# Causal and head attention on one core: norm steps, transposes, products and value tiles in another order

## The chip, the cores and the metric

The kernel runs on one NeuronCore of a Trainium2 chip, as one program with its engines' streams written out by hand: TensorE (PE), VectorE (DVE), ScalarE (ACT), GpSimd (POOL) and SyncE (SP), which wait for each other on semaphores. The metric is the device time of one execution, in microseconds (us).

## The reference

Two batches of 1024 image tokens and 128 text tokens (64 features each, float32) go through five stages, each added to the running state `h` of 2 x 1152 x 64:

```python
h = tok_ref(x)                          # gated attention: (gamma * q k^T) v, then PReLU
h = concatenate([h, txt_ref(x_txt)])    # polynomial embedding of 128 text tokens
h = h + attn_ref(_layernorm(h))         # causal stage: masked scores, softmax over the queries (axis=1), times v
h = h + ffn_ref(_layernorm(h))          # experts' stage: two layers, per group of 36 tokens a routed matrix
h = h + attn2_ref(_layernorm(h))        # head attention: 8 heads, sigmoid(8 q k^T) v, output, relu
h = h + moe_ref(_layernorm(h))          # 8 experts, the top 2 of each token
```

In `attn_ref` the softmax runs over the queries, for each key, and keeps only queries that come before the key; a tile of 128 keys thus needs the scores of the 128-query tiles up to its own. The text's tile is the last, so it needs all nine, and so does the first, whose first key has no query before it.

## The kernel before

Tokens lie in 18 tiles of 128, nine to a batch (`J = 9`, eight of image and one of text). A norm (`norm_step`, L372) is five VectorE steps over a part of the tiles: 0 the sum (L379), 1 the centring (L382), 2 the squares (L386, in the causal stage done by ScalarE at L405), 3 the sum of squares and the variance (L389, L391), 4 the scaling (L398), which waits for GpSimd's power of -0.5 (`rstd`, L332). Scaled tokens are transposed by TensorE into PSUM in groups of 4, 4 and 1 tiles (`transpose_group`, L428; the banks come from `tr_bank`) and copied into `x_t` (`copy_group`, L443).

**Causal stage.** 18 steps, one for each tile of keys, in the order of `C_ORDER`. Step n: TensorE's scores (`c_scores`, L653) into one of two pairs of banks, VectorE's maximum (L1189), ScalarE's exponential with the sum of the row (L1499), VectorE's reciprocal and the scaling of the tile's values (`c_scale_v`, L1158), TensorE's product into the banks 6 and 7 (`c_pv`, L701). Scores are issued two steps ahead and wait for the exponential two steps back. At the change of batch (n = 9) VectorE adds the first batch's result to `h` (`c_add`, L1173), and the second batch's first product waits for that. The text tile's queries have a product of their own in bank 5 (`c_text`, L685), added at L1184. Between the steps the second batch's norm, transposes, keys (`c_project`, L628, copied at L1143) and values (`c_values`, L637, copied at L1481) are made, and at the end the first norm of the experts' stage. GpSimd adds the experts' output bias to `h` ahead of time (`d_bias_out`, L338).

**Experts' stage.** `d_input` makes the hidden layer of a batch; then come 16 chunks of 288 tokens (`d_chunk`, L765), each read back by VectorE (`d_sum`, L1217) and passed through Relu by ScalarE (L1519). `D_NORM`, `D_TR_AT` and `D_IN_AT` say after which chunk the second batch's norm steps, transposes and input stand. Three `d_output` (L792) give the result, added in three parts (L1227); after each part follows a norm for head attention.

**Head attention.** 216 steps (`STEPS`) in six windows of 36 (`WIN`). Step n: scores (`scores`, L850), ScalarE's Tanh (`weights`, L1534), product (`pv`, L865). A `unit` (L818) makes the four queries' factors of nine steps; `values(t)` (L828) makes a tile's values for all heads, copied by VectorE for odd t and by ScalarE for even t. The first batch's nine tiles stand ahead of the first step, in three pairs of banks; the second batch's are spread over window 0 (`V_AT`), in the two side banks. `value_sum` (L837) needs the tokens' sum (L1280). ScalarE's table for Gelu is loaded at L1527, between the copies of transposed tokens and those of values.

The loop that issues the causal stage on TensorE stands at L724:

## Time and profile before

| what | us |
|---|---|
| median of 3 runs | 489.95 |
| lowest and highest | 488.07, 490.42 |
| the profiled execution | 488.15 |
| its span, first to last instruction | 486.0 |
| TensorE busy | 447.4 (92%) |
| ScalarE busy | 245.3 (50%) |
| VectorE busy | 202.5 (42%) |
| GpSimd busy | 49.6 (10%) |

All times in the rows below are counted from the start of the span. The clock column is the TensorE clock that was granted, as a share of full speed: 1.00 is 2.4 GHz, 0.50 is 1.2 GHz. A matmul of 32-bit floats shows as two records in the trace, so a count there is twice that of the program.

### The profile page before, as it was taken

Reading aid. Unit: us, or ns where it says so; the run is one execution under the profiler, and the core shown is the slowest. Engines: PE = TensorE matmul, PEld = TensorE weight load, DVE = VectorE, ACT = ScalarE, POOL = GpSimd, SP = SyncE. Lnnn points to the kernel's source line nnn. Section 1 sums busy time; section 2 is a strip of 40 time slices with the busy share of each in tenths; the row PEclk is TensorE's granted clock in tenths of the full one; section 3 lists DMA queues with packets and bytes.
Section 4 is the critical chain, followed back from the end, with each engine's and each line's share of the span. In section 5 each row is a group of like instructions: output and inputs, shape, how many; then the busy total and the mean of one; then the engine's idle time right before and its main releaser. Section 6 shows DMA issues by size and latency. Waiting matters only on the chain.

```text
span 486.0 us, 16283 instructions
## 1 busy us (share of the span) xinstructions
PE 447.4 (92%) x7230; PEld 279.0 (57%) x7230; DVE 202.5 (42%) x418; ACT 245.3 (50%) x357; POOL 49.6 (10%) x49
## 2 busy tenths in 40 slices
PE   5999697797969999999999999999999999999962
PEld 2445475675845555646765676556654766567632
DVE  3676856853664322123242306122612233231556
ACT  2223453433235555656656575557565665566540
POOL 2001300201110000013001300031001300130010
PEclk9999899999969999999999999999999999999996
DMA  7933333300010000000000000000000000000000
GB/s 275 319 109 104 105 101 101 101 14 1 3 48 1 3 1 1 2 3 1 1 11 1 1 4 9 3 1 1 3 9 2 3 1 11 2 1 1 11 1 9
DMA packets 14725, 16.84 MB, mean 35 GB/s; under 512 B 4098, under 2 KB 12866, under 8 KB 14658
## 3 DMA queue, kind: packets, MB, share of 16 engines
q1 hardware_dynamic: 14594, 15.82, 10.4%
q8 instruction: 57, 0.93, 0.8%
q14 instruction: 10, 0.08, 0.1%
q0 software_dynamic: 64, 0.00, 0.0%
HBM read 15.22 MB, written 0.59 MB: 33 GB/s over the span
## 4 chain that ended last, share of the span: by engine, by line
PE 77%; issue 9%; DVE 8%; POOL 2%; ACT 2%; DMA 1%; ACTq 0%; SPq 0%; DVEq 0%; POOLq 0%
PE ps L862 26%; PE ps L881 25%; PE ps L535 3%; PE ps L519 2%; PE ps L670 2%; PE ps L834 2%; PE ps L717 2%; PE ps L434 2%; PE ps L825 2%; PE ps L788 2%; PE ps L931 1%; POOL stat L332 1%; PE ps L918 1%; DVE small L1189 1%; DVE xs L398 1%
## 5 line engine op out<-in xcount | busy, mean ns | idle before, releaser
L1540 ACT ACTIVATE big<-ps 128x768 f32<-128x768 f32 x216 | 175.0, 811 | 120.8 <-PE ps L862 119.5
L862 PE MATMUL ps<-big,x_t 64*64 64x384 f32 x1728 | 187.0, 485 | 0.2 <-DVE mid L1262 0.2
L881 PE MATMUL ps<-big,mid 64*64 64x384 f32 x1728 | 185.7, 482 | 0.0
L881 PEld LDWEIGHTS ps<-big,mid 64*64 64x64 f32 x1728 | 82.2, 133 | 57.1 <-issue 22.4
L862 PEld LDWEIGHTS ps<-big,x_t 64*64 64x64 f32 x1728 | 76.8, 133 | 41.9 <-issue 13.7
L332 POOL TENSOR_TENSOR stat<-stat 128x3 f32<-128x3 f32 (+2 forms) x13 | 16.3, 1256 | 383.0 <-DVE stat L391 383.0
L1256 DVE COPY big<-ps 128x384 f32<-128x384 f32 x24 | 13.4, 557 | 93.2 <-PE ps L825 93.2
L1499 ACT ACTIVATE mid<-ps,small 128x1152 f32<-128x1152 f32 (+7 forms) x18 | 16.0, 890 | 20.5 <-DVE small L1189 18.3
L368 POOL TENSOR_TENSOR big<-small,big 128x24 f32<-128x24 f32 x5 | 20.8, 4165 | 28.4 <-DVE big L1315 28.4
L670 PE MATMUL ps<-front,x_t 64*64 64x512 f32 (+6 forms) x160 | 17.2, 495 | 6.0 <-ACT mid L1499 5.3
L1079 DVE TENSOR_TENSOR front<-ps,mid 128x1024 f32<-128x1024 f32 x16 | 19.5, 1221 | 6.3 <-PE ps L519 6.3
L717 PE MATMUL ps<-mid 64*64 64x64 f32 x816 | 18.7, 225 | 3.5 <-DVE mid L1170 1.7
L1369 DVE TENSOR_REDUCE raw<-big 128x64 f32<-128x576 f32 x18 | 20.8, 1154 | 0.6
L717 PEld LDWEIGHTS ps<-mid 64*64 64x64 f32 x816 | 17.6, 137 | 6.0 <-issue 3.4
L1353 DVE TENSOR_TENSOR big<-ps,big 128x512 f32<-128x512 f32 x18 | 12.4, 690 | 17.7 <-PE ps L931 17.7
L788 PEld LDWEIGHTS ps<-mid,big 128*64 128x64 f32 x512 | 18.0, 138 | 2.8
L535 PE MATMUL ps<-front,big 64*64 64x512 f32 x128 | 18.3, 599 | 1.4 <-DVE front L1079 1.4
L1189 DVE TENSOR_REDUCE small<-ps 128x1 f32<-128x1152 f32 (+7 forms) x18 | 16.9, 936 | 5.3 <-PE ps L676 4.4
L398 DVE TENSOR_TENSOR xs<-tmp,stat 128x384 f32<-128x384 f32 (+2 forms) x13 | 14.2, 1097 | 9.6 <-POOL stat L332 9.6
L519 PE MATMUL ps<-front 64*64 64x512 f32 x128 | 17.7, 590 | 0.4 <-DVE front L1059 0.4
L1262 DVE COPY mid<-ps 128x512 f32<-128x512 f32 x13 | 9.0, 690 | 21.9 <-PE ps L834 21.9
L931 PEld LDWEIGHTS ps<-raw,big 64*64 64x64 f32 x576 | 14.0, 148 | 7.1 <-ACT big L1553 3.5
(155 smaller groups left out, 401.1 us busy)
## 6 DMA issues: line engine op xcount, KB each, us to landing
big<-w_route SPq DMA_DIRECT2D x64, 128.0 KB, 2.1
mid<-gamma_t SPq DMA_DIRECT2D x8, 512.0 KB, 7.4
big<-w_factors SPq DMA_DIRECT2D x1, 576.0 KB, 11.3
out<-raw SPq DMA_DIRECT2D x6, 96.0 KB, 1.8
front<-x_stack SPq DMA_DIRECT2D x2, 256.0 KB, 3.8
big<-w_stack SPq DMA_DIRECT2D x1, 292.0 KB, 2.9
plain<-w_plain SPq DMA_DIRECT2D x1, 288.0 KB, 10.3
big<-w_late SPq DMA_DIRECT2D x1, 256.0 KB, 3.1
```

What stands on the lines that cost most here:

```text
L332: pool.tensor_tensor(stat[:, 2, t], stat[:, 1, t], stat[:, 3, t], ALU.pow).then_inc(s(st + "_rstd"), 1)
L368: pool.tensor_tensor(gate[1][:, t, :], base_e.unsqueeze(2).broadcast_to([P, KT, ME]), gate[0][:, t, :], ALU.pow).then_inc(s("f_exp"), 1)
L519: m = pe.matmul(ps[k * D:(k + 1) * D, o:o + BANK], ka[r * D:(r + 1) * D, b, j * P + k * D:j * P + (k + 1) * D], qa[r * D:(r + 1) * D, b, : ...
L535: m = pe.matmul(ps[k * D:(k + 1) * D, o:o + BANK], va[r * D:(r + 1) * D, b, j, :], pa[n % RA][r * D:(r + 1) * D, k * BANK:(k + 1) * BANK], ...
L670: pe.matmul(ps[k * D:(k + 1) * D, o + c0:o + c1], x, gc[b][r * D:(r + 1) * D, c0:c1], start=True, stop=False, skip_group_check=True)
L717: m = pe.matmul(ps[k * D:(k + 1) * D, o:o + D], pc[n % RC][r * D:(r + 1) * D, q * P + k * D:q * P + (k + 1) * D], vs[n % RC][r * D:(r + 1) ...
L788: m = pe.matmul(ps[k * D:(k + 1) * D, d0 + g * GT:d0 + (g + 1) * GT], wr[:, c * DG + g, l, k * D:(k + 1) * D], hid[l][:, o + g * GT:o + (g ...
L862: m = pe.matmul(ps[k * D:(k + 1) * D, o:o + CH], x, g_ring[u % GR][hd * D:(hd + 1) * D, :], start=True, stop=True)
L881: m = pe.matmul(ps[hd * D:(hd + 1) * D, o:o + CH], v, pe_ring[r * D:(r + 1) * D, n % RING, hd, :], start=first, stop=last, skip_group_chec ...
L1189: dve.reduce_max(small[:, n % 2:n % 2 + 1], ps[:, o:o + w], AX_X, negate=True).then_inc(s("c_max"), 1)
L1369: dve.reduce_sum(h[:, n, :], parts[i].rearrange("p e d -> p d e"), AX_X).then_inc(s("h5"), 1)
L1540: act.activation(pe_ring[:, n % RING, :, :], ps[:, o:o + 2 * BANK].rearrange("p (h t) -> p h t", h=2)[:, :, 0:CH], ACT.Tanh, scale=0.5 * f ...
```

## The change

It has five parts. (1) The second batch's norm in the causal stage no longer stands ahead of the first maximum: VectorE does one of its operations after each of the first four maxima, ScalarE's squares come after the second exponential, and the transposes and copies move one or two steps later, in banks 4, 5 and 4. The keys and values of the second batch follow one step later. (2) The second batch's order of tiles is another; its first scores wait for the copies of the keys alone, and those of tile 8, two steps on, for the values; the first batch's result is added one step later, and the second batch's products run two steps behind for two steps, then catch up. The text products go into the score banks. (3) GpSimd makes `plain`'s sum before the second power, and its bias addition waits for the scaling of the norm. (4) In the experts' stage the second batch's norm steps 0 to 3 stand ahead of the first chunk's sum and step 4 after the second; transposes and input are placed two and one chunks earlier. (5) The first three transposes for head attention stand ahead of the last two outputs; the first batch's value tiles are made one a step in the first steps, in the side banks, and the norms of the later parts stand between their copies on VectorE. The Gelu table is loaded at the end of the causal stage.

```diff
-        D_NORM = ((0, 1), (2, 3), (), (4,))
-        D_TR_AT, D_IN_AT = {5: (3, 4), 6: (5,)}, 6
+        D_NORM = ((), (4,))
+        D_TR_AT, D_IN_AT = {3: (3, 4), 4: (5,)}, 5
...
-        V_PAIR = ((0, 1), (2, 3), (4, 5))
         UNIT_AT = (3, 12, 21, 31)
+        UNIT_AT_0 = (5, 14, 23, 32)
+        V_EARLY_AT = (0, 1, 2, 3, 4, 6, 7)
...
-        V_AT = (5, 7, 9, 14, 16, 18, 23, 25, 27)
+        V_AT = (11, 12, 13, 17, 18, 19, 26, 27, 28)
...
-                pool.wait_ge(s("norm_xc"), nth("d", b))
+                pool.wait_ge(s("d_xn"), b + 1)
...
-        C_ORDER = ((7, 8, 6, 0, 5, 4, 3, 2, 1), (8, 7, 0, 6, 5, 4, 3, 2, 1))
+        C_ORDER = ((7, 8, 6, 0, 5, 4, 3, 2, 1), (7, 6, 8, 5, 0, 4, 3, 2, 1))
...
-        C_TEXT_ADD_AT = (J, J + C_ORDER[1].index(0) + 2)
+        C_TEXT_AT = (J - 2, 2 * J - 2)
...
                     pe.wait_ge(s("c_g"), 3 * (b + 1))
+                if n == 0 or (n > J and j == J - 1):
                     pe.wait_ge(s("c_v"), 2 * (b + 1))
...
-                if n == J - 2:
-                    c_text(C_ORDER[0].index(0))
-                if n >= 1:
-                    c_pv(n - 1)
-                if n == 1:
+                if n + 2 in C_TEXT_AT:
+                    c_text(C_TEXT_AT.index(n + 2))
+                if n == J + 3:
+                    c_pv(n - 2)
+                if n >= 1 and n != J + 1:
+                    c_pv(n - 2 if n == J + 2 else n - 1)
+                if n == 3:
                     pe.wait_ge(s("c_xn"), 2)
...
+            pe.wait_ge(s("d_z"), NDS)
+            pe.wait_ge(s("h3"), 1)
+            pe.wait_ge(s("e_xn"), 1)
+            for g in range(3):
+                transpose_group(pe, "e", g)
             d_output(1)
             d_output(2)
...
             unit(0, (6, 7))
-            for t in range(J):
-                if t >= 3:
-                    values_read(t - 3)
-                values(t, V_PAIR[t % 3])
-            values_read(7)
             scores(0)
-            values_read(8)
+            pe.wait_ge(s("h3"), 3)
             scores(1)
-            value_sum(0, side_banks(0)[0])
+            values(0, acc_banks(0))
+            values(1, side_banks(0))
...
+                if i in V_EARLY_AT:
+                    t = 2 + V_EARLY_AT.index(i)
+                    values_read(t - 1)
+                    if i > UNIT_AT_0[0]:
+                        pe.wait_ge(s("e_g"), 2)
+                    values(t, (X, Y))
+                if i == 8:
+                    values_read(J - 1)
                     pe.wait_ge(s("e_xn"), 3)
...
+                if i == 10:
+                    pe.wait_ge(s("e_xt"), 6)
+                    value_sum(0, X)
...
-            dve.wait_ge(s("h1"), 2)
-            norm_step(dve, "c", 1, 0)
-            norm_step(dve, "c", 1, 1)
...
                 if n == 0:
-                    norm_step(dve, "c", 1, 3)
+                    dve.wait_ge(s("h1"), 2)
+                    norm_step(dve, "c", 1, 0)
                 if n >= 1:
                     c_scale_v(n - 1)
                 if n == 1:
+                    norm_step(dve, "c", 1, 1)
+                if n == 2:
+                    norm_step(dve, "c", 1, 3)
+                if n == 3:
                     norm_step(dve, "c", 1, 4)
...
-                if n == J + 1:
+                if n == J + 2:
                     c_add(0)
...
             c_add(1)
+            dve.wait_ge(s("h2"), 2)
+            for i in range(4):
+                norm_step(dve, "d", 1, i)
...
+            act.activation(small[:, 8:9], stat[:, 3, 0:1], ACT.Gelu).then_inc(s("f_table"), 1)
             transposes_act(act, "d", 0)
...
                 weights(n)
+                if n == 0:
+                    copy_even(0, acc_banks(0))
+                if n in (1, 3, 5):
+                    copy_even(n + 1, side_banks(0))
```

How the engines' order changes at three places. In the rows each operation has its line, so L1189 of before is L1198 of the change, L379 is L380, L398 is L399, and so on by the same few lines.

VectorE at the start of the causal stage, from the addition that ends the stage ahead; before:

```order
L1085 SCALAR_TENSOR_TENSOR raw<-raw,small 128x512
L379 TENSOR_REDUCE stat<-raw 128x9
L382 SCALAR_TENSOR_TENSOR tmp<-stat,raw 128x576
L1189 TENSOR_REDUCE small<-ps 128x1
L389 TENSOR_REDUCE stat<-tmp 128x9
```

and with the change:

```order
L1095 SCALAR_TENSOR_TENSOR raw<-raw,small 128x512
L1198 TENSOR_REDUCE small<-ps 128x1
L380 TENSOR_REDUCE stat<-raw 128x9
L1198 TENSOR_REDUCE small<-ps 128x1
L1170 RECIPROCAL small<-small 128x1
L1177 TENSOR_SCALAR mid<-front,small 128x64
L383 SCALAR_TENSOR_TENSOR tmp<-stat,raw 128x576
```

The first maximum (`small<-ps`) moved ahead of the norm's sum and centring.

TensorE in the experts' stage (L784 and L788 are a chunk, L434 transposes, L761 the input of the second batch); before, from the sixth chunk:

```order
L784 MATMUL ps<-mid,plain 64x288 x2
L788 MATMUL ps<-mid,big 64x36 x16
L434 MATMUL ps<-plain,xs 128x128 x8
L784 MATMUL ps<-mid,plain 64x288 x2
L788 MATMUL ps<-mid,big 64x36 x16
L434 MATMUL ps<-plain,xs 128x128
L761 MATMUL ps<-x_t,w_cd 64x384 x6
```

and with the change, from the fourth chunk:

```order
L782 MATMUL ps<-mid,plain 64x288 x2
L786 MATMUL ps<-mid,big 64x36 x16
L435 MATMUL ps<-plain,xs 128x128 x8
L782 MATMUL ps<-mid,plain 64x288 x2
L786 MATMUL ps<-mid,big 64x36 x16
L435 MATMUL ps<-plain,xs 128x128
L782 MATMUL ps<-mid,plain 64x288 x2
L786 MATMUL ps<-mid,big 64x36 x16
L759 MATMUL ps<-x_t,w_cd 64x384 x6
```

The transposes stand two chunks earlier, and a chunk stands between the last of them and the input.

TensorE from the last output to the second step of head attention (L799 outputs, L825 unit, L834 value tiles, L842 value sum, L862 scores, L881 products); before:

```order
L799 MATMUL ps<-plain,mid 64x64 x18
L434 MATMUL ps<-plain,xs 128x128 x9
L825 MATMUL ps<-x_t,raw 64x192 x4
L834 MATMUL ps<-raw,x_t 64x256 x36
L862 MATMUL ps<-big,x_t 64x384 x8
L842 MATMUL ps<-small,raw 64x1 x8
L862 MATMUL ps<-big,x_t 64x384 x4
```

and with the change:

```order
L435 MATMUL ps<-plain,xs 128x128 x9
L797 MATMUL ps<-plain,mid 64x64 x18
L828 MATMUL ps<-x_t,raw 64x192 x4
L868 MATMUL ps<-big,x_t 64x384 x8
L837 MATMUL ps<-raw,x_t 64x256 x8
L868 MATMUL ps<-big,x_t 64x384 x4
L887 MATMUL ps<-big,mid 64x384 x4
L837 MATMUL ps<-raw,x_t 64x256 x4
```

The transposes come ahead of the outputs, and seven of the nine value tiles (four matmuls each) stand behind steps.

## Rows read from the trace of the kernel before

**Rows 1.** The page: share of busy time, and the granted clock in 40 slices.
```profile
PE 447.4 (92%) x7230; PEld 279.0 (57%) x7230; DVE 202.5 (42%) x418; ACT 245.3 (50%) x357; POOL 49.6 (10%) x49
...
PEclk9999899999969999999999999999999999999996
```

**Rows 2.** Stages: us, busy PE, PEld, DVE, ACT, POOL (counts); clock, DMA share, GB/s.
```profile
48.60:99.90 51.30, 41.77 (x1168) 30.89 (x1161) 36.11 (x75) 22.25 (x47) 6.92 (x5) 0.93 0.35 99
99.90:132.90 33.00, 28.81 (x651) 23.18 (x645) 17.51 (x29) 10.38 (x23) 4.99 (x3) 1.00 0.01 3
132.90:150.80 17.90, 12.41 (x160) 8.40 (x161) 10.39 (x21) 7.44 (x14) 2.17 (x2) 0.71 0.10 33
150.80:204.30 53.50, 53.50 (x709) 28.87 (x710) 12.95 (x21) 29.16 (x37) 0.00 (x0) 1.00 0.01 2
```

**Rows 3.** Timeline, causal stage: start, length (us), engine, line, operation [idle before <-releaser].
```profile
50.51 0.75 DVE L379 TENSOR_REDUCE stat<-raw 128x9 f32<-128x576 f32 x1
...
51.97 1.22 DVE L1189 TENSOR_REDUCE small<-ps 128x1 f32<-128x1024 f32 x1
...
56.71 1.95 PE L670 MATMUL ps<-front,x_t 64*64 64x512 f32 x12 [0.17 <-ACT mid L1499]
...
61.78 1.23 ACT L1499 ACTIVATE mid<-ps,small 128x1152 f32<-128x1152 f32 x1
...
77.64 1.29 PE L670 MATMUL ps<-front,x_t 64*64 64x512 f32 x12
```

**Rows 4.** Half-microsecond windows at the clock's changes, columns as in rows 2.
```profile
54.50:55.00 0.50, 0.50 (x4) 0.18 (x8) 0.50 (x1) 0.00 (x0) 0.50 (x1) 0.67 0.02 8
...
58.00:58.50 0.50, 0.50 (x10) 0.22 (x5) 0.50 (x2) 0.00 (x0) 0.00 (x0) 0.92 0.05 16
...
95.50:96.00 0.50, 0.04 (x4) 0.05 (x4) 0.46 (x4) 0.43 (x1) 0.00 (x0) 0.62 0.11 35
...
136.50:137.00 0.50, 0.00 (x0) 0.00 (x0) 0.47 (x2) 0.00 (x0) 0.00 (x0) 0.58 0.00 0
...
146.50:147.00 0.50, 0.50 (x12) 0.37 (x8) 0.19 (x1) 0.15 (x1) 0.00 (x0) 0.68 0.00 0
```

**Rows 5.** Timeline around the change of batch.
```profile
73.35 1.29 PE L670 MATMUL ps<-front,x_t 64*64 64x512 f32 x12 [0.53 <-ACT front L1481]
...
75.33 0.47 ACT L1499 ACTIVATE mid<-ps,small 128x256 f32<-128x256 f32 x1 [2.09 <-PE ps L697]
...
80.33 1.42 DVE L1179 TENSOR_TENSOR raw<-ps,raw 128x512 f32<-128x512 f32 x2 [1.44 <-PE ps L717]
...
81.89 1.16 PE L717 MATMUL ps<-mid 64*64 64x64 f32 x64 [0.73 <-DVE raw L1179]
...
83.17 1.22 ACT L1499 ACTIVATE mid<-ps,small 128x1152 f32<-128x1152 f32 x1 [3.40 <-DVE small L1189]
```

**Rows 6.** Timeline, L398 beside GpSimd's addition and alone.
```profile
92.46 1.40 POOL L341 TENSOR_TENSOR raw<-raw,plain 128x576 f32<-128x576 f32 x1
...
92.53 2.55 DVE L398 TENSOR_TENSOR xs<-tmp,stat 128x1152 f32<-128x1152 f32 x1 [0.97 <-POOL stat L332]
...
131.90 1.36 DVE L398 TENSOR_TENSOR xs<-tmp,stat 128x1152 f32<-128x1152 f32 x1 [1.37 <-POOL stat L332]
```

**Rows 7.** Timeline of TensorE in the experts' stage.
```profile
112.60 1.09 PE L434 MATMUL ps<-plain,xs 128*128 128x128 f32 x8 [1.41 <-DVE xs L398]
...
116.42 0.88 PE L761 MATMUL ps<-x_t,w_cd 64*64 64x384 f32 x8 [0.93 <-ACT x_t L446]
```

**Rows 8.** Timeline on the way into head attention and in its first window.
```profile
141.48 1.28 ACT L1527 ACT_TABLE_LOAD   x1
...
150.78 0.88 PE L862 MATMUL ps<-big,x_t 64*64 64x384 f32 x8
...
160.50 0.61 PE L834 MATMUL ps<-raw,x_t 64*64 64x256 f32 x8
...
160.93 0.82 PE L862 MATMUL ps<-big,x_t 64*64 64x384 f32 x8
```

More of the change, by code:

```diff
@@ L334, in _ @@
             pool.wait_ge(s("expo"), 1)
[L335 to L342 removed]
+            rstd("c", 0)
             pool.wait_ge(s("plain_rest_in"), 16)
@@ L418, in tr_bank @@
             if st == "c":
-                return (4, 5, 4, 5, 5, 5)[n]
+                return (4, 5, 4, 4, 5, 4)[n]
             if st == "d" and n < 3:
@@ L708, in c_pv @@
                     pe.wait_ge(s("h2"), 1)
-                if b and j == 0:
-                    c_text(n)
                 for q in c_queries(j):
@@ L933, in second_layer @@
                 m.then_inc(s("f_y"), 1)
-            pe.wait_ge(s("e_xn"), 1)
-            pe.wait_ge(s("h3"), 3)
-            for g in range(3):
-                transpose_group(pe, "e", g)
             pe.wait_ge(s("merged"), 2)
@@ L1369, in add_parts, with copy_early @@
                 dve.reduce_sum(h[:, n, :], parts[i].rearrange("p e d -> p d e"), AX_X).then_inc(s("h5"), 1)
+            def copy_early(t):
+                copy_values(t, side_banks(0), s("e_v_odd"))
             copy_unit(0)
-            sum_tokens(0)
-            for t in range(1, J, 2):
-                copy_values(t, V_PAIR[t % 3], s("e_v_odd"))
-            copy_value_sum(0, side_banks(0)[0])
+            copy_early(1)
+            dve.wait_ge(s("h3"), 3)
+            norm_first(dve, "e", 1)
+            copy_early(3)
+            norm_first(dve, "e", 2)
+            copy_early(5)
+            copy_unit(1)
             norm_second(dve, "e", 1)
+            copy_early(7)
+            copy_early(8)
             norm_second(dve, "e", 2)
@@ L1379, in _ @@
                 copy_transposed(g)
[L1380 to L1388 removed]
+            sum_tokens(0)
+            copy_value_sum(0, side_banks(0)[0])
+            sum_tokens(1)
+            for m in range(PAIRS - 1):
+                for t in range(J + 3 * m, J + 3 * m + 3):
+                    copy_values(t, side_banks(0), s("e_v_late"))
+                if m == PAIRS - 2:
+                    copy_value_sum(1, side_banks(0)[0])
+                copy_unit(m + 2)
             for f in range(K - 1):
@@ L1487, in _ @@
             signs(1)
-            norm_act(act, 1)
             for n, (b, j) in enumerate(CSTEP):
@@ L1526, in _, with copy_even @@
                 copy_group(act, "e", g)
-            act.activation(small[:, 8:9], stat[:, 3, 0:1], ACT.Gelu).then_inc(s("f_table"), 1)
-            for t in range(0, J, 2):
-                o = V_PAIR[t % 3][0] * BANK
+            def copy_even(t, banks):
+                o = banks[0] * BANK
                 act.wait_ge(s("e_v"), t + 1)
```

97 lines of the change are left out of this document (44 added, 53 removed).

## Prediction

> **What bounds the kernel now.** I read the page first, then the busy time by stage, then each stage's timeline. TensorE is busy 92% of the span, and its granted clock is in its low tenths in three places only [rows 1]. The table by stage says what each can give [rows 2]: in the causal stage (48.6 to 99.9 us) TensorE works 41.8 of 51.3 us, in the experts' stage (99.9 to 132.9) 28.8 of 33.0, and on the way into head attention (132.9 to 150.8) 12.4 of 17.9, most of that at half clock (mean 0.71). From 150.8 on it is busy without a gap, at full clock: there only TensorE work added or removed counts. So the change can gain at most what TensorE idles, or works slowly, between 48.6 and 150.8.
>
> **The causal stage.** (a) Its start. VectorE runs the second batch's norm sum and centring before the first maximum, which begins at 51.97, though TensorE finished the first step's scores by 49.9. The change puts them behind it, one a step; the maximum begins where the sum began, at 50.51: 1.46 us sooner for it, and for the exponential and the third step's scores that wait on it [rows 3]. In the trace TensorE idles from 50.9 to 54.5 and its clock is halved in the half microsecond at 54.5, until 58.0 [rows 4]. With the change 0.85 us of scores falls into that stretch and the next scores come at 55.2, so it stays nearly idle; I leave the half clock where it is. The text step's scores, 2.05 us at full clock (from 77.64 to the product that follows at 79.69), would then run from 55.2 to 58.7 against 56.71 to 59.4: 0.8 us. Their exponential gains more: it waited behind ScalarE's copy of transposed tokens and began at 61.78; the copy now comes after it, and it begins when its maximum (1.35 us) ends, about 60.15. I take **1.6 us**. Bounds: 0.8, if only the scores' end counts; 3.0, if the clock doesn't fall at all.
> (b) Up to the second batch's first scores. Before, they waited for both copies of the second batch's values, began at 73.35, and the exponential in front waited 2.09 us for the text product behind them [rows 5]. Now they wait for the keys' copies only (the values are needed two steps on), and the text product goes into the next score bank two steps sooner. Counting on from (a), scores of 0.3 to 0.7 us and products of 0.4 to 1.16 us [rows 3, 5], TensorE reaches them at 70.9: 2.5 in all, so **0.9 us** more. Bounds 0 to 1.5. The two transposes put side by side stay behind the norm's scaling and are hidden under products.
> (c) Change of batch. VectorE waited 1.44 us for the first batch's last product, queued behind two sets of scores, before adding it; the next maximum stood behind that, and ScalarE idled 3.40 us [rows 5]. Now the addition comes a step later, when its product is long done, and the new batch's first product waits two steps; the two that pile up (1.16 us each) run under exponentials. The 1.44 us goes; what is late next is the exponential of the widest step (1152 columns), since TensorE has no product left to put ahead of the scores behind it. **1.4 us**; bounds 0, if that new gap takes it all, and 2.
> (d) The scaling of the norm for the experts (L398) takes 2.55 us beside GpSimd's 1.40 us addition, and 1.36 us where GpSimd rests [rows 6]. The addition now waits for the scaling. In the causal stage every maximum behind it waits, so **1.2 us**. The added wait holds on GpSimd only the next norm's power, which is asked for microseconds later. What the addition meets now is a 128x64 scaling of values (0.25 us); the trace never shows these two together. Bounds 0 and 0.8 us (what is left of the addition then); I charge **0.3**.
> The Trainium skill, SBUF — State Buffer, section "Who interferes with whom", says a GpSimd operation and a VectorE one that needs both ports exclude each other for the whole instruction; the trace agrees for L398 (1.36 becomes 2.55). By the same rule a scaling in a two-port mode would be shut out too, which speaks against this change: with it the charge would be 0.8, the sum 0.5 higher.
> (e) The tail. Before, the last products and nine transposes ran at half clock from 95.5 on, which costs about 1.6 us [rows 4]. Now the ScalarE table load (1.28 us, and 0.2 for its activation) stands between the last exponential and the copies TensorE waits for [rows 8]; where it stood it was hidden. I set the two against each other: **0**. Bounds: 1.6 lost if the clock falls again, 0.3 won.
> Causal stage: 1.6 + 0.9 + 1.4 + 1.2 - 0.3 + 0 = **4.8 us**.
>
> **The experts' stage.** TensorE stands 1.41 us for the second batch's scaled tokens after six chunks, and 0.93 us for the copy of the ninth tile after the seventh [rows 7]. The change does four norm operations before the first chunk is read back and the scaling right after the second, so its result is due near the end of the fourth chunk, where the transposes now stand; the ninth tile's copy gets a whole chunk (1.42 us) of cover. Both waits go: **2.3 us**. The first chunk's sum is held back by about 0.6 us, which nobody waits for until the fifth chunk. Bounds 1.4 (one wait returns) and 2.9. The expert weights' DMAs are not moved past anything: SP issues the last of them before 96, and the late ones are first read in the tenth chunk, near 112.
>
> **Into head attention.** Before, from the last chunk's end (132.9) to the third step's scores (150.78) it is 17.9 us [rows 8]: both outputs, 3.3 us idle while VectorE norms two parts, nine transposes, one unit and nine value tiles, from 136.5 to 146.8 at half clock [rows 4], each tile waiting for copies. With the change, counted from the same end: 1.2 us (VectorE's last sums, which free the transposes), 1.2 for nine transposes, 1.25 for the outputs, 0.4 for the unit, 0.9 until it is copied, 1.3 for two steps' scores, 0.85 for two value tiles: 7.1 us to the third step's scores. Still to do then: seven tiles at 0.43 us (L834 at 160.50, next scores at 160.93 [rows 8]), 3.0 us; the value sum 0.5; about 0.5 of new wait, as its token sum (1.34 us on VectorE) is asked for right behind the last transposes; and 0.25 of small waits that the old steps had fall away. 7.1 + 3.0 + 0.5 + 0.5 - 0.25 = 10.85, so **7.0 us**. The copies of seven tiles are covered if they finish within 1.29 us, the step that follows: 0.69 us each on VectorE, 0.58 on ScalarE; VectorE's norm of 2.4 us stands ahead of the second odd copy and ends just before it is due. ScalarE has 0.9 us free per step. Bounds: 3.5, if the clock falls here all the same, and 8.
>
> **Sum.** 4.8 + 2.3 + 7.0 = 14.1. The profiled execution took 488.15 us (span 486.0), which gives 474.0; the median shown is 1.8 above it (489.95), and against that it is **475.9 us**, which I forecast.
>
> **The rivals.**
> *TensorE bounds the causal steps.* It was already busy 41.8 of 51.3 us there; if the wait that (c) removes comes back as the gap before the text step's scores, and (b) is product time, 2.3 us is lost: 478.2. For it: with no product between, TensorE must idle through an exponential of 1.2 us. Against: ScalarE's 3.40 us gap hangs on VectorE alone [rows 5].
> *The clock falls at the entry of head attention anyway.* There are two idle pieces left, 1.2 and 0.9 us. Against it: 2.5 us of work lies between them, where before the fall at 136.5 TensorE had done only the outputs since the last chunk, and at 111.2 to 112.6 it idled 1.41 us [rows 7] with no fall near. If it falls, the loss is half of the 3.3 us that the first fall lasted, up to half of the 10.2 of the last: 1.7 to 5, middle 3.3: 479.2.
> *GpSimd's addition shuts out what now follows it.* As L398 was held for most of the addition's 1.40 us [rows 6], the scaling of values would be held to its end (0.8 us instead of my 0.3), and in the experts' stage the two sums behind the scaling, and with them the ninth tile's transpose, by 0.8: 0.5 + 0.8 more, 477.2. The rule of the Trainium skill's page SBUF — State Buffer is this rival's. Against: the sums there read one operand from PSUM.
> *Slower: the clock falls there and stays.* Before, it stayed down for 10 us while TensorE was almost fully busy. If it did so through the first nine steps, now 1.72 us each with their value tiles, they would cost 15.5 us more, the entry 2.5: 493.9. It decides only if those steps have waits of their own, so copies would have to come late by more than the 0.5 us of slack each has. Against: at 146.8 it came back as soon as the tiles ran without gaps.
> *Nothing left of it:* the causal terms return as TensorE gaps, and the last fall returns whole: near 488.
>
> **Chances.** Forecast 0.58 (own range 472.5 to 478.0), TensorE-bound causal steps 0.20, fall at the entry 0.12, addition 0.05, nothing 0.02, slower 0.03. The range holds the forecast and the next three and leaves out the last two and the outer edges: 472.0 to 481.0. A measurement here tells about 0.5% (2.4 us) from no change; faster by more 0.95, within 0.02, slower 0.03.
>
> **What would show it.** Right: the first maximum about 50.5 and the experts' first chunk near 97.7; L398 (now L399) about 1.4 us in all its wide uses; no TensorE wait on it in the experts' stage; clock 1.0 from 133 to 150 less the shift, and the third step's scores 7 us after the last chunk. Wrong: a clock row of 0.5 there; ScalarE or VectorE as releaser of the first window's TensorE waits by more than 1 us in sum; a TensorE gap over 2.5 us at the change of batch; a first window whose end has not moved by 14 us.

## The result, and the profile after

| | before | changed |
|---|---|---|
| median of the comparison | 489.01 us | 474.76 us |
| lowest and highest | 488.04, 490.42 | 474.04, 475.39 |
| the profiled execution, and its span | 488.15, 486.0 | 474.22, 472.1 |
| mean granted clock of its span | 0.974 | 0.990 |

The ratio is 0.9706, 95% interval 0.9671 to 0.9741: 14.3 us less by the medians, against a forecast of 14.1 less, or 475.9, which was counted from the 489.95 of the first table. Measured twice more beside the experiments, the changed kernel took 475.88 and 475.83 us.

The page of the changed kernel, lines as in [rows 1]:

```profile
PE   5999798799899999999999999999999999999961
...
PEclk9999999999999999999999999999999999999996
```

TensorE's clock is up in every slice but the last. To see where the 13.9 us of the spans went, both traces are cut at the same events: the start of the gated addition (L1085 before, L1095 now) that opens the causal stage, the first chunk, the last chunk's end, the third step's scores. The fourth column is a second profiled execution of the same changed kernel, of which more below.

| stretch, us | before | changed | changed, second profile | predicted |
|---|---|---|---|---|
| up to the gated addition | 49.72 | 50.21 | 50.12 | 0 |
| causal stage, to the first chunk | 52.77 | 47.05 | 48.67 | -4.8 |
| experts' stage, to the last chunk's end | 30.38 | 28.09 | 28.09 | -2.3 |
| to the third step's scores | 17.91 | 6.95 | 6.95 | -10.8 |
| from there to the end | 335.22 | 339.80 | 339.77 | +3.8 |
| span | 486.0 | 472.1 | 473.6 | -14.1 |

Windows of the changed kernel (columns as in [rows 2]): the causal stage, the experts' stage, the way into head attention. TensorE now works 27.3 of 28.1 us in the second, and the clock is 1.00 in all three.

```profile
50.21:97.26 47.05, 37.81 (x1160) 28.75 (x1151) 36.02 (x77) 24.19 (x50) 5.02 (x3) 1.00 0.36 103
97.26:125.35 28.09, 27.30 (x633) 22.55 (x633) 14.43 (x26) 8.76 (x20) 5.03 (x3) 1.00 0.03 8
125.35:132.30 6.95, 5.09 (x85) 3.58 (x89) 2.47 (x6) 3.05 (x7) 0.00 (x0) 1.00 0.24 76
```

Timeline of the changed kernel, causal stage (columns as in [rows 3]):

```profile
50.88 1.22 DVE L1198 TENSOR_REDUCE small<-ps 128x1 f32<-128x1024 f32 x1
...
53.38 0.98 PE L672 MATMUL ps<-front,x_t 64*64 64x448 f32 x8 [2.02 <-ACT mid L1514]
...
59.24 1.22 ACT L1514 ACTIVATE mid<-ps,small 128x1152 f32<-128x1152 f32 x1 [2.06 <-DVE small L1198]
...
70.54 1.09 PE L672 MATMUL ps<-front,x_t 64*64 64x512 f32 x8 [0.41 <-DVE front L1153]
...
78.84 1.29 PE L672 MATMUL ps<-front,x_t 64*64 64x512 f32 x12 [1.69 <-ACT mid L1514]
...
87.70 0.54 PE L672 MATMUL ps<-front,x_t 64*64 64x192 f32 x4 [1.33 <-issue]
...
87.97 1.36 DVE L399 TENSOR_TENSOR xs<-tmp,stat 128x1152 f32<-128x1152 f32 x1 [0.95 <-POOL stat L333]
...
89.41 1.41 POOL L346 TENSOR_TENSOR raw<-raw,plain 128x576 f32<-128x576 f32 x1 [1.47 <-DVE xs L399]
...
90.03 0.84 DVE L1177 TENSOR_SCALAR mid<-front,small 128x64 f32<-128x64 f32 x1
...
91.70 0.80 PE L712 MATMUL ps<-mid 64*64 64x64 f32 x36 [0.93 <-issue]
```

The first maximum starts where VectorE's addition ends; the third 1152-column exponential starts 9.03 us after the addition began, before it was 12.06 [rows 3]. L399 takes 1.36 us instead of 2.55 [rows 6]; GpSimd's addition starts behind it, and the scaling of values that meets it takes 0.84 us and ends at 90.87, when the addition ends (90.82). By the Trainium skill's page SBUF — State Buffer ("Who interferes with whom") one of the two is held for the other's whole instruction, and the trace agrees. Two TensorE gaps without a releaser, 1.33 and 0.93 us, stand near the end; the kernel before had two there as well, 0.30 and 0.75 us.

Timeline of the changed kernel's TensorE into head attention and in its first steps; before in [rows 8]:

```profile
126.53 1.20 PE L435 MATMUL ps<-plain,xs 128*128 128x128 f32 x9 [1.18 <-DVE mid L1232]
127.66 1.27 PE L797 MATMUL ps<-plain,mid 128*64 128x64 f32 x36
128.86 0.56 PE L828 MATMUL ps<-x_t,raw 64*64 64x192 f32 x8
130.10 1.52 PE L868 MATMUL ps<-big,x_t 64*64 64x384 f32 x16 [0.68 <-DVE big L1264]
131.44 1.04 PE L837 MATMUL ps<-raw,x_t 64*64 64x256 f32 x16
132.30 0.83 PE L868 MATMUL ps<-big,x_t 64*64 64x384 f32 x8
...
145.37 0.88 PE L887 MATMUL ps<-big,mid 64*64 64x384 f32 x8 [0.26 <-DVE mid L1270]
...
147.58 0.88 PE L887 MATMUL ps<-big,mid 64*64 64x384 f32 x8 [0.26 <-DVE mid L1270]
...
152.92 0.57 PE L845 MATMUL ps<-small,raw 64*64 64x1 f32 x14 [0.28 <-DVE small L1288]
```

Two products, those of tiles 7 and 8, wait for the copies of values made just ahead of them. The 37th step starts at 188.35 us, 13.5 us sooner than before (201.86); from there to the last step nothing changed.

### The profile page after: what moved, and what is told of

It reads as the page before. It is cut to its first block, busy times and chain, and to the rows that moved or that the text cites. A ratio compares the mean times of both kernels' runs of the same rounds, so it can differ in the third digit from the quotient of the medians.

```text
span 472.1 us, 16282 instructions
## 1 busy us (share of the span) xinstructions
PE 439.5 (93%) x7230; PEld 279.9 (59%) x7230; DVE 200.9 (43%) x419; ACT 243.5 (52%) x356; POOL 48.6 (10%) x49
## 4 chain that ended last, share of the span: by engine, by line
PE 76%; issue 10%; DVE 8%; ACT 2%; POOL 2%; DMA 1%; ACTq 0%; SPq 0%; DVEq 0%; POOLq 0%
PE ps L868 27%; PE ps L887 26%; PE ps L536 3%; PE ps L786 3%; PE ps L520 2%; PE ps L837 2%; PE ps L782 2%; PE ps L828 1%; DVE small L1198 1%; PE ps L937 1%; PE ps L435 1%; PE ps L672 1%; PE ps L924 1%; POOL stat L333 1%; POOL big L369 1%
## 5 line engine op out<-in xcount | busy, mean ns | idle before, releaser
L887 PEld LDWEIGHTS ps<-big,mid 64*64 64x64 f32 x1728 | 84.7, 133 | 55.6 <-issue 17.6
L868 PEld LDWEIGHTS ps<-big,x_t 64*64 64x64 f32 x1728 | 79.2, 133 | 38.5 <-issue 9.0
L1361 DVE TENSOR_TENSOR big<-ps,big 128x512 f32<-128x512 f32 x18 | 12.4, 691 | 17.3 <-PE ps L937 17.3
L712 PE MATMUL ps<-mid 64*64 64x64 f32 x816 | 17.7, 221 | 1.0 <-issue 0.9
L1198 DVE TENSOR_REDUCE small<-ps 128x1 f32<-128x1152 f32 (+7 forms) x18 | 16.9, 937 | 3.5 <-PE ps L678 3.0
L786 PE MATMUL ps<-mid,big 128*64 128x36 f32 x512 | 17.4, 224 | 0.0
L1540 ACT ACTIVATE mid<-mid 128x288 f32<-128x288 f32 x16 | 6.9, 443 | 19.7 <-DVE mid L1232 19.7
```

What stands on the lines that cost most here:

```text
L712: m = pe.matmul(ps[k * D:(k + 1) * D, o:o + D], pc[n % RC][r * D:(r + 1) * D, q * P + k * D:q * P + (k + 1) * D], vs[n % RC][r * D:(r + 1) ...
L786: m = pe.matmul(ps[k * D:(k + 1) * D, d0 + g * GT:d0 + (g + 1) * GT], wr[:, c * DG + g, l, k * D:(k + 1) * D], hid[l][:, o + g * GT:o + (g ...
L868: m = pe.matmul(ps[k * D:(k + 1) * D, o:o + CH], x, g_ring[u % GR][hd * D:(hd + 1) * D, :], start=True, stop=True)
L887: m = pe.matmul(ps[hd * D:(hd + 1) * D, o:o + CH], v, pe_ring[r * D:(r + 1) * D, n % RING, hd, :], start=first, stop=last, skip_group_chec ...
L1198: dve.reduce_max(small[:, n % 2:n % 2 + 1], ps[:, o:o + w], AX_X, negate=True).then_inc(s("c_max"), 1)
```

## Experiments

### The three parts, each alone

Kernel before plus one part at a time: the causal parts (1) to (3); (4) alone; (5) alone.

> The kernel before with parts (1) to (3) alone; the Gelu table is still loaded on the way into head attention. Theory A, that the three stages' gains stand apart and add up: of the 13.9 us that the two spans differ by, 5.7 arose in the causal stage, so the time falls by 5.5 to 6.1 us against the kernel before, the granted clock shows no half-clock stretch between 50 and 60 us and still one at the entry of head attention. Rival B, that the clock stays up early only because the whole program is denser: the half clock near 55 us returns and the gain is 4 us or less. In both, L399's wide use in the causal stage takes 1.36 us, and the scaling of values beside GpSimd's addition 0.8 us.

> The kernel before with the experts' part (4) alone. Theory A: both waits (1.41 us on the scaled tokens, 0.93 on the ninth tile's copy) go, 2.3 us less. GpSimd's addition for the second batch now starts beside the scaling right after the second chunk, which then takes 2.5 instead of 1.36 us, but nobody waits for it before the fourth chunk, so it costs nothing here. Rival B: this scaling at 2.5 us holds the sums behind it and the chunks wait: 1.2 us or less is gained.

> The kernel before with part (5) alone, the Gelu table still loaded ahead of the first Tanh. Theory A, gains add up: 6.0 us less, no half clock between 133 and 150 us, third step's scores 7 us after the last chunk's end, and TensorE waits of 0.4 us each for the copies of tiles 7 and 8. The table load stands where ScalarE idled 2.57 us, so it costs nothing. Rival B, that the load is late for the first Tanh: 1 us less gain, and an idle TensorE ahead of the third step's scores. Rival C, that the clock falls here without the other parts: 2 to 4 us less gain.

| | ratio to before (95%) | us less, medians | causal stage | experts' stage | entry | rest |
|---|---|---|---|---|---|---|
| causal alone | 0.9885 (0.9838 to 0.9933) | 3.9 | -6.0 | +3.6 | +0.3 | 0.0 |
| experts' alone | 0.9979 (0.9949 to 1.001) | 0.2 | -0.5 | -1.1 | -0.7 | -0.4 |
| entry alone | 0.9870 (0.9814 to 0.9925) | 5.5 | +0.6 | 0.0 | -11.0 | +4.9 |

(The last four columns compare each profile with that of before.) The medians' gains add up to 9.6 us, not 14: theory A, that they add up, fell, and the profiles show two reasons. A median of these kernels mixes executions in which the clock fell at different places: the ten with the experts' part alone lie between 485.45 and 490.04 us with mean clocks from 0.967 to 0.980, and the profiled one (485.68) is among the fastest, so its columns show 2.5 us less where the median shows 0.2.

First, the clock. With the causal part alone its own stage gained 6.0 us (5.7 expected), though half clock did return, from 53.5 to 57 us, as that run's rival B had it; its table load for Gelu stands outside the stage, which is worth about 1 us, as shown under Three mends. But the clock, which had not fallen there before, also fell in the experts' stage and stayed down 10.2 us, which made that stage 3.6 us longer; the fastest of the four executions (482.89, mean clock 0.980 against 0.967 of the profiled one) gained 5.8. Windows of that kernel there and at the entry:

```profile
112.00:121.00 9.00, 9.00 (x116) 6.81 (x114) 1.39 (x3) 1.47 (x3) 0.00 (x0) 0.50 0.01 2
136.00:144.00 8.00, 6.37 (x53) 4.71 (x57) 4.74 (x11) 4.00 (x7) 2.17 (x2) 0.50 0.22 70
```

Just ahead of it, in that kernel, TensorE had waited 0.93 and 0.76 us at the second batch's input; the first of these is what part (4) removes. That these waits brought the fall is not shown: the entry alone has the same two, and its clock stayed up there.

Second, a part that needs another. With the experts' part alone a wait stayed. Its TensorE timeline:

```profile
109.22 1.09 PE L434 MATMUL ps<-plain,xs 128*128 128x128 f32 x8 [1.16 <-DVE xs L398]
```

The scaling now runs earlier, beside GpSimd's addition, and takes 2.55 us; I had expected that nobody waits for it. The stage gained 1.1 us, not 2.3, the size that rival B gave, but by another path: not the chunks waited, the transposes did. The entry alone did all of its own (6.95 us to the third step's scores); the Gelu table, still loaded there, cost nothing.

### The value tiles in pairs again

The changed kernel with all nine tiles ahead of the first step; only the transposes stay ahead of the outputs.

```diff
-            scores(0)
-            pe.wait_ge(s("h3"), 3)
-            scores(1)
-            values(0, acc_banks(0))
-            values(1, side_banks(0))
+            for t in range(J):
+                if t >= 3:
+                    values_read(t - 3)
+                if t == 2:
+                    pe.wait_ge(s("h3"), 3)
+                values(t, V_PAIR[t % 3])
```

> The changed kernel, but with all nine value tiles of the first batch ahead of the first step in three pairs of banks, and the norms of the later parts before their copies, as before; only the three transposes stay ahead of the outputs. It splits the 6.0 us of the head-attention part. Theory A, spreading the tiles over the steps is most of it (TensorE waits for VectorE's norms and copies otherwise): third step's scores 13.5 to 15.5 us after the last chunk's end against 6.95, and 3 to 4.5 us of the 6.0 lost. Rival B, moving the transposes was most of it (the 3.31 us wait and the half clock that followed): 2 us or less lost against the changed kernel.

480.57 us, ratio 0.9809 (0.9768 to 0.9849); the third step's scores came 17.01 us after the last chunk's end, later than either side of the expectation. Theory A held: 10.06 of the 10.96 us gained at the entry are the spreading (the norms on VectorE went back with the tiles, so it is both together). Behind the entry this kernel is 4.99 us shorter, as the tiles no longer stand there, so what the spreading is worth in the end is 5.1 us, a little above the 3 to 4.5 of theory A. TensorE's timeline of this kernel:

```profile
133.71 1.09 PE L836 MATMUL ps<-raw,x_t 64*64 64x256 f32 x16 [1.86 <-DVE raw L1232]
137.79 3.95 PE L836 MATMUL ps<-raw,x_t 64*64 64x256 f32 x40 [2.98 <-DVE mid L1265]
```

With the tiles in pairs TensorE stands 1.86 us for the second output's addition (which follows a norm on VectorE) and 2.98 us for the first odd copy, behind the other norm and the token sum; in the second wait the clock fell for 3.4 us. Spread out, the same norms stand between copies and steps cover them.

### The clock's fall at the start of the causal stage

The changed kernel itself, again; and with the norm's sum and centring put back ahead of the first maximum.

> The changed kernel itself once more, as the measure for the runs beside it, and a second look at its clock. Its first profile showed no half clock before the last 10 us; the kernel with tiles in pairs, which has the same causal stage, showed 3.4 us of it at 55 us. Theory A, that the clean start belongs to the changed kernel: again none, first wide exponential of the second step pair (the third 1152-column row, 9.03 us after the last gated addition began) at 9.0 us. Rival B, that the fall at 55 us comes in some executions of this program and not in others: a fall of 3.4 us and that exponential at 10.4 to 10.8 us; the time 1 to 2 us above 474.2.

```diff
             a_add(1)
+            dve.wait_ge(s("h1"), 2)
+            norm_step(dve, "c", 1, 0)
+            norm_step(dve, "c", 1, 1)
...
-                if n == 0:
-                    dve.wait_ge(s("h1"), 2)
-                    norm_step(dve, "c", 1, 0)
...
-                if n == 1:
-                    norm_step(dve, "c", 1, 1)
```

> The changed kernel with the second batch's norm sum and centring ahead of the first maximum again. Theory A: the first maximum begins 2.25 instead of 0.67 us after the gated addition, and the stage is 1.5 us longer if the clock is the same, 3.0 to 3.4 us if it falls at 55 us in this one and not in the changed kernel. Rival B: only the wait is moved, since TensorE has enough behind it: under 0.7 us.

Rival B held for the clock. In this second execution of the same program it fell at 55 us; a window of it, and its scores and exponential:

```profile
55.50:58.50 3.00, 3.00 (x23) 1.57 (x25) 1.61 (x5) 1.45 (x3) 1.24 (x1) 0.50 0.37 101
```

```profile
55.33 2.40 PE L672 MATMUL ps<-front,x_t 64*64 64x512 f32 x12 [0.84 <-ACT mid L1514]
...
60.77 1.23 ACT L1514 ACTIVATE mid<-ps,small 128x1152 f32<-128x1152 f32 x1 [3.68 <-DVE small L1198]
```

The text step's scores take 2.40 us, 1.29 where the clock stayed up; the exponential behind them starts 10.65 instead of 9.03 us after the addition, and the stage is 1.62 us longer. Over all profiles, variants included: half clock near 55 us in 5 of the 10 that have the new start, in all 4 that have the old (before, experts' alone, entry alone, norm ahead). So few do not settle whether the new start makes the fall rarer.

Norm ahead: 476.89 us, 1.0 above the changed kernel beside it (475.88); both profiles have the fall, and the stage is 49.45 against 48.67 us, 0.78 more. The first maximum does start 2.25 instead of 0.67 us after the addition, but the second exponential only 0.92 later: in the changed kernel the norm's sum stands between the two maxima. Theory A's 1.5 was too much.

A third profile of the changed kernel showed falls of 3.4 us at 54 and at 81 us, span 474.1.

> The changed kernel a third time, beside the next two: 474 to 476.5 us. The fall of the clock near 55 us comes or not (it came in one of its two profiles); both are within the theory. The two TensorE gaps without a releaser, inside scores(16) and ahead of product(15), are expected again, 0.4 to 1.4 us each, each ending 2.4 to 2.8 us after a 16 KB packet of TensorE's instructions arrived.

### GpSimd's addition beside the scaling again

```diff
-                pool.wait_ge(s("d_xn"), b + 1)
+                pool.wait_ge(s("norm_xc"), nth("d", b))
```

> The changed kernel with GpSimd's bias addition waiting for the centring alone, as before. Theory A (step d): the wide scaling takes 2.5 instead of 1.36 us in the causal and the experts' stage, the scaling of values after it 0.26 instead of 0.84 us, so 0.5 us is lost in the causal stage; in the experts' stage the transposes behind the fourth chunk had no wait, and 1.2 us of delay of the scaling costs 0.3 to 0.8 us there. Together 0.8 to 1.3 us slower. Rival B: the causal stage gives back the whole 1.1 us, as every maximum behind waits, and the experts' stage nothing.

477.82 us (changed: 475.88). VectorE and TensorE of this kernel:

```profile
87.93 2.55 DVE L399 TENSOR_TENSOR xs<-tmp,stat 128x1152 f32<-128x1152 f32 x1 [0.96 <-POOL stat L333]
91.18 0.25 DVE L1177 TENSOR_SCALAR mid<-front,small 128x64 f32<-128x64 f32 x1
...
102.25 2.56 DVE L399 TENSOR_TENSOR xs<-tmp,stat 128x1152 f32<-128x1152 f32 x1 [0.89 <-POOL stat L333]
```

```profile
104.86 1.09 PE L435 MATMUL ps<-plain,xs 128*128 128x128 f32 x8 [1.16 <-DVE xs L399]
```

The causal stage is 0.60 us longer than in the changed profile with the same clock (47.65 against 47.05), near theory A's 0.5; the experts' stage 1.20 (29.29 against 28.09), more than its 0.8: the whole delay is waited for. So of this part's 1.8 us the larger share arises a stage later than where the prediction put it.

### The change of batch without the delay

```diff
-                if n == J + 3:
-                    c_pv(n - 2)
-                if n >= 1 and n != J + 1:
-                    c_pv(n - 2 if n == J + 2 else n - 1)
+                if n >= 1:
+                    c_pv(n - 1)
...
-                if n == J + 2:
+                if n == J + 1:
                     c_add(0)
```

> The changed kernel with the second batch's products one step behind throughout, and the first batch's result added one step earlier (after the tenth step's maximum + 1, as in the kernel before); order of tiles, text products and waits for values stay as changed. Theory A (step c as predicted): the delay is what removed the 1.44 us wait at the change of batch; the addition waits for its product again and the stage is 1.0 to 1.5 us longer. Rival B: the other edits there already let the last product of the first batch end (near 74 us) before the addition would start (75.2 us); then the next maximum comes 0.5 us later, but product(9) fills 1.1 us of the 1.69 us in which TensorE waits at 78.8 us, and the stage is between 0.4 us shorter and 0.5 longer. To be read in the profile as the time from the gated addition to the first chunk, 47.05 us where the clock stays up and 48.7 where it falls near 55 us.

478.63 us, ratio 0.9777 (0.9752 to 0.9803); the changed kernel's latest ratio is 0.9727 (0.9700 to 0.9754). Theory A held, and its cost was more. The timeline of this kernel:

```profile
77.60 1.42 DVE L1184 TENSOR_TENSOR raw<-ps,raw 128x512 f32<-128x512 f32 x2 [1.11 <-PE ps L712]
79.05 1.36 DVE L1196 TENSOR_REDUCE small<-ps 128x1 f32<-128x1152 f32 x1
...
80.44 1.22 ACT L1512 ACTIVATE mid<-ps,small 128x1152 f32<-128x1152 f32 x1 [3.17 <-DVE small L1196]
...
81.80 2.01 PE L672 MATMUL ps<-front,x_t 64*64 64x512 f32 x12 [1.48 <-ACT mid L1512]
```

I had taken the first batch's last product to end near 74 us; but it stands behind scores(11) on TensorE, which wait for an exponential, so the addition waits 1.11 us. Counted from the gated addition that wide exponential is at 30.58 against 28.89 us in the changed execution whose clock also fell at 55: 1.69. Then the clock fell at 82 and at 95 us, 3.4 us each, and the stage ended 3.45 us later (52.12 against 48.67).

### The two gaps without a releaser

First the expert weights' loads, then TensorE's own instructions.

```diff
-            for g0, g1 in ((0, EARLY), (EARLY, GROUPS)):
-                if g0:
+            for g0, g1 in ((0, EARLY), (EARLY, 56), (56, GROUPS)):
+                if g0 == 56:
+                    sp.wait_ge(s("c_pv"), 2 * J)
+                if g0 == EARLY:
```

> The changed kernel with the last eight 128 KB loads of the experts' weights held back until the causal stage's last product. TensorE had two gaps in the causal stage that nothing in the profile released, 1.33 us at 86.4 (inside scores) and 0.93 at 91.7 us (ahead of a product), while these loads ran. Theory A, that instruction fetch is late behind the weights: both gaps go, and the stage is 0.8 us shorter (the first is hidden behind the wide scaling on VectorE). Rival B, that the gaps have to do with TensorE's own instructions at that place: both stay, 0.8 to 1.4 us. In both, the loads end near 106 us and are first read near 110, so nothing is lost there; if the tenth chunk waits for them, that wait is named apart.

```diff
             for n in range(NCS):
+                if n == J:
+                    pe.wait_ge(s("c_v"), 2 * B)
+                    for i in range(16):
+                        pe.matmul(ps[0:D, 4 * BANK:4 * BANK + D], ident[0:D, 0:D], ident[0:D, 0:D], start=True, stop=True)
```

> The changed kernel with 16 idle matmuls (64x64, into a free bank, never read) ahead of scores(11), where TensorE waited 0.47 us: 64 more TensorE instructions before the two gaps. Theory A, that a gap is a wait for the next 16 KB of instructions (256 of 64 bytes): each gap moves 64 instructions (32 matmul records and their weight loads) up the program, out of scores(16) into the product ahead of it, and from ahead of product(15) to inside product(14). Rival B, that the gaps belong to what stands there (a wait for a semaphore that the profile does not show, a bank): they stay between the same two instructions.

With the weights held the gaps stay, 1.06 and 0.66 us, and the stage is 47.02 us (47.05): theory A fell there (474.97 us in all, 475.88 beside it). The two gaps also cost the changed kernel next to nothing: they are 1.33 and 0.93 us in its first profile and 0.79 and 0.38 in its second, and from the third 1152-column exponential to the first chunk both take 38.02 us. What sets that stretch comes under Three mends. The 16 extra matmuls moved both gaps. The page's instruction queue of the changed kernel, and TensorE's timeline of the shifted one:

```profile
q8 instruction: 57, 0.93, 0.8%
```

```profile
87.23 0.62 PE L712 MATMUL ps<-mid 64*64 64x64 f32 x27 [0.57 <-issue]
87.64 0.37 PE L672 MATMUL ps<-front,x_t 64*64 64x192 f32 x3
...
90.96 0.80 PE L712 MATMUL ps<-mid 64*64 64x64 f32 x36 [0.66 <-issue]
92.00 0.69 PE L712 MATMUL ps<-mid 64*64 64x64 f32 x32 [0.24 <-DVE mid L1181]
```

The first gap had stood after four records of the 64x192 scores; now 28 records of the product ahead of them (27, and one among the scores) come behind it: 32 further up, as theory A says. Behind the second gap 68 records of products stand before the transposes, where it was 36: 32 again, so it lies inside product(14). Each of the six gaps of these three kernels (changed, weights held, shifted) ended 2.4 to 3.0 us after a packet of that queue began and 1.4 to 1.6 us after it ended. So TensorE waits for its own instructions, in a dense stretch: in the changed kernel 112 matmul records of products, with as many weight loads, take 2.20 us from 82.60 on. The Trainium skill's page Advanced Engine Details and Errata, section ISA Cache, gives a cache line of 16 KB, 256 instructions, with two lines; the trace agrees with the line's size, 0.93 MB in 57 packets. By that figure the 57 packets hold, as an estimate, 14592 instructions, and TensorE's matmuls and weight loads are 14460, so the queue would be TensorE's. Why the 16 KB come late I did not try.

The extra matmuls cost 1.04 us, more than the 0.47 us of wait they stood in, so this is no way to mend it.

### Three mends

```diff
                 pool.wait_ge(s("d_xn"), b + 1)
+                if b == 0:
+                    pool.wait_ge(s("c_vs"), 2 * J)
...
             unit(0, (6, 7))
+            unit(1, (0, 1))
             scores(0)
...
-        V_EARLY_AT = (0, 1, 2, 3, 4, 6, 7)
+        V_EARLY_AT = (0, 1, 2, 3, 4, 5, 6)
...
-            act.activation(small[:, 8:9], stat[:, 3, 0:1], ACT.Gelu).then_inc(s("f_table"), 1)
             transposes_act(act, "d", 0)
...
             for g in range(3):
                 copy_group(act, "e", g)
+            act.activation(small[:, 8:9], stat[:, 3, 0:1], ACT.Gelu).then_inc(s("f_table"), 1)
```

> The changed kernel with three mends: GpSimd's first bias addition waits for the last scaling of values; the Gelu table is loaded ahead of the first Tanh, where ScalarE idled 2.57 us; the second unit is made right behind the first, into the banks 0 and 1, so that each of the tiles 2 to 8 is made two steps before its product. Theory A: the scaling beside the addition takes 0.26 instead of 0.84 us but product(15) still starts at the end of its gap, so 0 to 0.3 us there; 0.2 to 0.3 us for the load; 0.9 us for the two waits of 0.45 us ahead of the products of tiles 7 and 8; 1.1 to 1.5 us less in all. Rival B: the scaling sets product(15) after all and the stage gives 0.6 more, 1.7 to 2.1 in all. Rival C: the copy of the second unit holds VectorE's first copy of values and the waits come back in the first steps: 0.5 us or less in all.

473.97 us, ratio 0.9700 (0.9673 to 0.9727); the changed kernel beside it 475.83, 0.9727 (0.9700 to 0.9754). The intervals overlap, so it is the profiles that speak: this one against the changed kernel's first, both without a fall in these stages, spans 470.1 and 472.1. VectorE and GpSimd of this kernel:

```profile
90.13 0.26 DVE L1177 TENSOR_SCALAR mid<-front,small 128x64 f32<-128x64 f32 x1
...
91.95 1.41 POOL L348 TENSOR_TENSOR raw<-raw,plain 128x576 f32<-128x576 f32 x1 [3.91 <-DVE mid L1177]
```

The scaling is back at 0.26 us and the causal stage is 46.15 us (-0.90), the size that rival B gave. But that doesn't show that the scaling did it: the table load left the stage in the same edit. Two other profiles tell the two apart. Second profile of the changed kernel:

```profile
91.56 0.83 DVE L1177 TENSOR_SCALAR mid<-front,small 128x64 f32<-128x64 f32 x1
...
93.34 1.28 ACT L1527 ACT_TABLE_LOAD   x1
...
94.75 1.25 ACT L447 COPY x_t<-ps 128x512 f32<-128x512 f32 x3
95.37 0.33 PE L435 MATMUL ps<-plain,xs 128*128 128x128 f32 x1 [1.20 <-ACT x_t L447]
```

The kernel with the causal part alone, where the load stands at the entry:

```profile
90.83 0.83 DVE L1164 TENSOR_SCALAR mid<-front,small 128x64 f32<-128x64 f32 x1
...
92.34 1.09 PE L434 MATMUL ps<-plain,xs 128*128 128x128 f32 x8
...
93.67 0.33 PE L434 MATMUL ps<-plain,xs 128*128 128x128 f32 x1 [0.24 <-ACT x_t L446]
```

In the first, ScalarE's copies of the transposed tokens stand behind the load, and TensorE waits 1.20 us for one of them. In the second the scaling is just as slow, but nothing stands ahead of the copies, and TensorE waits 0.24 us. From the third 1152-column exponential to the first chunk it is 38.02 us in the changed kernel's first profile and in its second, 37.05 with the causal part alone and 37.12 with the three mends. So taking the load out accounts for the whole gain, and the fast scaling shows nothing beyond it; the changed kernel with the load alone moved was not run. The instruction gaps were shorter here (0.80 and 0.66 us), which is why product(15) starts 0.82 us sooner.

From the third step's scores to the end it is 338.59 us (-1.21): both waits of tiles 7 and 8 are gone (0.88), and the second unit's 0.33 us now fill part of the 0.68 us in which TensorE waited at the entry (0.35 left). The load at the entry cost nothing (6.95 us as before it).

## Why the prediction was right, and where not

The causal terms, each read between the same events in three executions (before; changed; changed again, with the fall at 55 us):

| step | predicted | no fall | fall at 55 |
|---|---|---|---|
| (a) to the third 1152-column exponential | 1.6 | 3.03 | 1.41 |
| (b) on to the second batch's first scores | 0.9 | 0.27 | 0.27 |
| (c) on to the norm's variance | 1.4 | 1.73 | 1.74 |
| (d) on to the maximum behind the wide scaling | 1.2 | 1.08 | 1.08 |
| (d) charge and (e) tail, to the first chunk | -0.3 | -0.39 | -0.40 |
| sum | 4.8 | 5.72 | 4.10 |

(a) "I leave the half clock where it is" is the assumption that failed as stated: the fall is not fixed by the program; it comes in some executions. The 1.6 us was right for those where it comes (1.41), and its upper bound, 3.0 "if the clock doesn't fall at all", for the others (3.03). Only 0.8 of it is the moved norm steps (norm ahead, 0.78); the rest I ascribe to ScalarE's copy of transposed tokens behind the exponential, which wasn't tried alone.

(b) was over-sized by 0.6: the products stand in that stretch whatever the change, and where TensorE had waited 0.53 us for the copy of the values it now waits 0.41 for that of the keys. (c) was right in mechanism and 0.3 small; without the delay the wait came back (1.11 us), with the wide exponential 1.69 us later. (d) was right at 1.08, but the charge of 0.3 was 0.58: the scaling of values was held to the end of the addition, as the third rival said; with the load out of the stage that delay shows nowhere in the time (Three mends). In the experts' stage the sums were not held: two of them took 0.82 us beside the addition, 0.81 without it. (e) the half clock at 95 did go in all three profiles. Set against it stood the table load, which cost 0.96 us: from the maximum behind the wide scaling to the first chunk it is 7.49 us before, 7.88 changed and 6.92 with the causal part alone, which has the same held scaling and no load there. "Where it stood it was hidden" was right; moving it was a loss.

The experts' stage gave 2.29 us for 2.3. That working left out that 1.2 of it hangs on GpSimd's new wait: with part (4) alone the stage gained 1.09.

Into head attention: 6.95 us to the third step's scores for 7.1. From there on the cost was 4.6 us, predicted 3.75; up to the last step it was 4.97, and the last stage, which the change leaves alone, was 0.39 us shorter, which is luck. The step that failed is "the copies of seven tiles are covered if they finish within 1.29 us": with the second unit in the sixth slot, tiles 7 and 8 are made one step before use, and two products came 1.09 and 1.12 us behind the start of their scores instead of 0.65, 0.9 us in all. Making the unit early took these 0.9 back; the other 0.3 of the miss I can't assign. The second rival, a fall of the clock at the entry, came in none of three profiles of the changed kernel, and did come (3.4 us) when the tiles stood in pairs.

The first rival, TensorE as the bound of the causal steps, came in part. The gap that it named does stand ahead of the text step's scores, 1.69 us at 78.84, and (b) was mostly product time; but (c) gave its 1.7 us all the same, so 0.6 of the rival's 2.3 us was lost, all of it in (b). Of the signs of being wrong one came, narrowly: the first window's end moved by 13.5 us, not 14.

The sum, 14.1, met 13.9 in the first pair of profiles and would have met 12.4 in the second. That it came so close is partly luck, as misses of both signs met: 0.9 us more than forecast in the causal stage, 0.7 less in head attention, 0.5 lost ahead of both; with the fall near 55 us the causal stage gives 0.7 less instead.

## What to carry to other kernels

Gains of single stages need not add up where TensorE's clock can fall: stage by stage they were 3.9, 0.2 and 5.5 us, all together 14, so judge such a change whole, and compare profiles stage by stage with the clock's falls beside them. When several copies must precede a loop, make each one or two steps ahead of its use inside the loop, two where the copying engine has other work. Where two engines' operations hold each other up, move the free one: waiting for the wide scaling saved 1.8 us here. A table load belongs where its engine idles anyway: at the entry it cost nothing, ahead of copies that TensorE waits for about 1 us.

## What was unexpected of the hardware

- The same program's clock fell near 55 us in two of three profiles and not in the other, worth 1.6 us of a stage. The Trainium skill's page TensorE: Matmul & The Clock Gate, Part 1, says that the number of slow matmuls at a kernel's start varies from run to run of one kernel. Here it is a fall in the middle that comes and goes.
- TensorE ran out of instructions for 0.4 to 1.3 us twice in a dense stretch of the causal stage, in every profile of the changed kernel and with the weights' loads held back; 64 more instructions ahead moved the gaps up by as many.
- A 128x64 scaling (0.26 us) met by GpSimd's addition took 0.84 us, ending with it.
